# RWKV stage: reciprocal square roots by one GpSimd power instead of Newton rounds on VectorE, twelve state slots, reads eight steps behind

## The chip, the cores and the metric

The kernel runs on one core of a Trainium2 chip. A core has a matrix engine (TensorE, PE in the profile; its weight loads are PEld), VectorE (DVE), ScalarE (ACT), GpSimd (POOL) and a queue engine that issues transfers (SyncE, SP). Each engine works through its own list of instructions in order, and engines wait for each other through semaphores. The metric is device time in microseconds (us) of one execution.

## The reference

Four layers run one after another on four sequences of 512 tokens with 512 channels: a cross attention, two RWKV layers of 32 heads of 16 channels, and a latent attention. The change touches the two RWKV layers alone. One of them, cut to what matters:

```python
def _ln(x, w, b):
    m = jnp.mean(x, axis=-1, keepdims=True)
    v = jnp.mean((x - m) ** 2, axis=-1, keepdims=True)
    return (x - m) * jax.lax.rsqrt(v + EPS) * w + b

xa = _ln(x, ln1_w, ln1_b)
sx = shift(xa) - xa
# five mixes of xa and sx; from them w (decay), r, k, v, g
def step(s, inp):
    k_l, v_l, w_l, r_l = inp
    a = k_l[..., :, None] * v_l[..., None, :]
    out = jnp.einsum('bhs,bhst->bht', r_l, faaaa * a + s)
    return (a + w_l[..., None] * s, out)
_, outs = jax.lax.scan(step, s0, seq)
y = outs.transpose(1, 0, 2, 3)
gm = jnp.mean(y, axis=-1, keepdims=True)
gv = jnp.mean((y - gm) ** 2, axis=-1, keepdims=True)
y = ((y - gm) * jax.lax.rsqrt(gv + EPS)).reshape(B, L, C) * gn_w + gn_b
x = x + y * g @ Wo.T
xc = _ln(x, ln2_w, ln2_b)
# channel mix of xc with fWk, fWr, fWv, added to x
```

Three reciprocal square roots stand in it: two layer norms (one number for each token) and the norm of each head's output (one for each token and head).

## The kernel before

**Items and steps.** One item is one sequence in one RWKV layer; there are 8. Time lies along the free dimension: the state of one head row and value row j is a row of 512 tokens, so one step T is a scan over all 512 tokens for 128 (head, key) partitions and one value row. An item has 4 groups of 8 heads (g) with 16 value rows (j) each, which makes 64 steps, and 512 steps in all.

**What a step does.** TensorE spreads the values of two rows over the partitions (`spread`, L955) into one of two pairs of PSUM banks. VectorE multiplies that pair by the keys into `rw_kv` (L1101, for two steps at once) and scans (`tensor_tensor_scan`, L1107) with the decays into a slot of the ring `rw_S`. ScalarE puts the initial state into column 0 of four slots (`first`, L1262). GpSimd multiplies the slot by the receptance (L1374). TensorE sums over the keys of four steps at once (`read`, L966) into bank 4; four reads make one group's output.

**What a group then does** (`group`, ten steps): take bank 4 (TAKE_Y, with the product r*k on GpSimd, L1384), add the bonus term (COEF on TensorE and VectorE, L976 and L1131; ADD_Y on GpSimd, L1389), subtract the head's mean (CENTRE, L980), sum the squares (VAR, L985), form the reciprocal root on VectorE (VAR and NEWTON: a scaled copy L1136, a first guess by integer arithmetic L1120 and L1122, and three Newton rounds of L1112, L1114, L1116), turn and spread it (TURN_R, L990; SPREAD_R, L995 and L1147), scale (SCALE_Y, L1287) and gate (GATE_Y on GpSimd, L1394). The layer norms (`norm_rsqrt`) take the same rounds for 4 columns in the tile `rw_nstd`.

**Beside the steps** of an item run the front of the next item and the back of the item before: norm, turn (L1005), shifted difference `rw_sx` on GpSimd (L1412), its use on VectorE (`xx`, L1203; `ffn_mix`, L1190), small matmuls (`lora` L1050, `mix` L1039, evicted by L1217; `rank` L1057; `decay` L1065) and eight weight products of 16 matmuls each (`gemm`, L1029 and L1031; W_G's eviction is L1236, W_FV's L1233, W_O's L1229).

**The order.** `timeline()` writes one list of events; every engine walks the same list and does its share, so an engine's order is the list's order. For each step it puts, in this order: the spread of two steps later (even steps), `first` (every fourth step), the step itself (`recur`), the group steps that are due, the units of front and back that are ready within a budget, and the read. A read of steps 4a to 4a+3 stands at step 4a+5, and a group's ten steps stand `GROUP_AT` steps behind its last read. The group's variance stands at the steps 11, 27, 43 and 59 of an item, the rounds two and three one step later. A scan waits until the read of the step eight earlier (`SLOTS`) has emptied its slot. A spread waits for the kv product of two pairs earlier. All group and side results go through three PSUM banks in turn (`ring_bank`).

## Time and profile before

| | us |
|---|---|
| median of 3 runs | 4563.69 (4563.56 to 4566.95) |
| the profiled execution | 4561.62 |
| its span, from the first to the last instruction | 4559.8 |
| of it, the 512 steps (first scan to the end of the last) | 962.3 to 2938.9 |
| busy over the span: PE, DVE, POOL, ACT | 3818.1, 2979.0, 1633.6, 1462.1 |

Before 962.3 stand the first attention layer and the front of the first item, behind 2938.9 the back of the last item and the last layer. The page's chain of the work that ended last belongs to the last layer and says nothing on the steps; they are read from the busy time of stretches, the waits, and the timelines of single engines.

### The profile page before, as it was taken

The numbers are of one execution on the slowest core, as the hardware profiler recorded it, in microseconds if no ns is written. First come the engines' busy times: TensorE is split into PE (matmuls) and PEld (weight loads), VectorE is DVE, ScalarE is ACT, GpSimd is POOL, SyncE is SP. The second block draws the span as 40 slices with busy tenths as digits, with TensorE's granted clock in tenths as the row PEclk, the third lists the DMA queues.
The fourth block names the chain that finished last, engine by engine and source line by source line (L and its number), as shares of the span: only waits on it lengthen the run. The fifth ranks groups of instructions, "written<-read, shape, count | busy, mean of one in ns | idle before, by whom it ended". The sixth has DMA issues, their size and how long they took to land. (4 is left out here: it accounts for less than half of the span.)

```text
span 4559.8 us, 45695 instructions
## 1 busy us (share of the span) xinstructions
PE 3818.1 (84%) x15488; PEld 1833.4 (40%) x15488; DVE 2979.0 (65%) x4588; ACT 1462.1 (32%) x3020; POOL 1633.6 (36%) x1455
## 2 busy tenths in 40 slices
PE   6988989578887969878796985769999999989988
PEld 3544545233333423333333332324544544544543
DVE  4776868368997878888787889714812821840660
ACT  5675858111111211111121111103711720641550
POOL 1011010257756656575655655613202202201310
PEclk9999999788888979888897986779999999999999
DMA  5042240211011110101111010123113213212311
GB/s 138 10 90 41 59 80 1 75 37 37 19 37 56 56 64 28 49 35 42 50 46 56 28 60 15 46 114 118 46 64 109 61 46 120 58 57 76 85 45 37
DMA packets 89640, 261.61 MB, mean 57 GB/s; under 512 B 14272, under 2 KB 37696, under 8 KB 72512
## 3 DMA queue, kind: packets, MB, share of 16 engines
q1 hardware_dynamic: 68960, 211.72, 14.6%
q0 software_dynamic: 18432, 37.77, 3.5%
q10 hardware_dynamic: 2016, 9.19, 0.5%
q8 instruction: 124, 2.03, 0.2%
q14 instruction: 108, 0.88, 0.1%
HBM read 208.83 MB, written 49.81 MB: 57 GB/s over the span
## 5 line engine op out<-in xcount | busy, mean ns | idle before, releaser
L1374 POOL TENSOR_TENSOR rw_S<-rw_S,rw_recept 128x512 f32<-128x512 f32 x512 | 728.9, 1431 | 601.0 <-DVE rw_S L1107 545.2
L1107 DVE TENSOR_TENSOR_SCAN rw_S<-rw_decay,rw_s,rw_kv 128x512 f32<-128x512 f32 x512 | 819.3, 1618 | 9.0
L1031 PE MATMUL psum<-rw_xf,rw_w 128*128 128x512 f32 x1280 | 598.2, 617 | 11.0 <-DVE rw_xf L1217 6.4
L482 ACT ACTIVATE l_p<-l_nz,l_nmax 128x512 f32<-128x512 f32 x512 | 365.5, 716 | 63.7 <-DVE l_nmax L425 62.4
L1859 ACT ACTIVATE l_p<-l_nz,l_nmax 128x1024 f32<-128x1024 f32 x256 | 294.4, 1150 | 262.6 <-DVE l_nmax L1779 252.8
L1031 PEld LDWEIGHTS psum<-rw_xf,rw_w 128*128 128x128 f32 x1280 | 245.2, 197 | 322.8 <-issue 309.4
L303 PE MATMUL psum<-ident,l_p 128*128 128x128 f32 x2048 | 324.5, 283 | 47.5 <-ACT l_pT L471 43.8
L1637 PE MATMUL psum<-ident,l_p 128*128 128x128 f32 x2048 | 317.7, 287 | 40.7 <-ACT l_wv L1849 16.2
L425 DVE CUSTOM_DVE_ANT_0 l_nz<-psum,l_mask 128x512 f32<-128x512 f32 x512 | 331.1, 683 | 12.5 <-PE psum L313 8.7
L1101 DVE TENSOR_TENSOR rw_kv<-psum,rw_key 128x1024 f32<-128x1024 f32 x256 | 312.2, 1220 | 29.9 <-PE psum L955 20.3
L955 PE MATMUL psum<-rw_value_parts,rw_pick 32*128 32x512 f32 x1024 | 212.0, 497 | 139.1 <-DVE rw_kv L1101 136.5
L303 PEld LDWEIGHTS psum<-ident,l_p 128*128 128x128 f32 x2048 | 244.1, 144 | 201.5 <-ACT l_pT L471 114.6
L1637 PEld LDWEIGHTS psum<-ident,l_p 128*128 128x128 f32 x2048 | 232.1, 143 | 213.2 <-DVE l_wv L1761 53.7
L1779 DVE CUSTOM_DVE_ANT_0 l_nz<-psum,l_mb 128x1024 f32<-128x1024 f32 x256 | 310.2, 1214 | 3.0 <-PE psum L1650 3.0
L1894 POOL TENSOR_TENSOR l_parts<-l_part,l_parts 128x512 fp32r<-128x512 f32 x48 | 60.8, 1267 | 682.2 <-ACT l_parts L1842 682.2
L966 PE MATMUL psum<-rw_S,rw_places 128*32 128x512 f32 x1024 | 163.9, 713 | 156.0 <-POOL rw_S L1374 156.0
L1828 DVE TENSOR_TENSOR l_att<-psum,l_att 128x512 f32<-128x512 f32 x16 | 9.9, 683 | 420.6 <-PE psum L1719 420.6
L1418 POOL TENSOR_TENSOR rw_xf<-rw_xf,rw_xa 128x512 f32<-128x512 f32 x160 | 227.2, 1447 | 72.7 <-DVE rw_xf L1217 72.7
L313 PE MATMUL psum<-l_ks,l_qs 96*128 96x512 bf16 x512 | 203.6, 401 | 51.3 <-DMA l_qs<-q_parts 29.9
L1907 POOL DMA_DIRECT2D l_stack<-q_parts x192 | 97.2, 506 | 398.1 <-PE psum L1650 389.6
L955 PEld LDWEIGHTS psum<-rw_value_parts,rw_pick 32*128 32x128 f32 x1024 | 86.0, 208 | 348.5 <-DVE rw_kv L1101 184.5
L1711 PE MATMUL psum<-l_oT,l_m 128*128 128x512 f32 x512 | 222.5, 596 | 3.4 <-DVE l_oT L1821 3.4
(205 smaller groups left out, 6191.5 us busy)
## 6 DMA issues: line engine op xcount, KB each, us to landing
rw_w<-in_rw_w SPq DMA_DIRECT2D x64, 1024.0 KB, 4.8
l_stack<-k_parts POOLq DMA_DIRECT2D x192, 128.0 KB, 2.6
k_parts<-l_parts SPq DMA_DIRECT2D x32, 512.0 KB, 2.7
l_part<-in_l_m SPq DMA_DIRECT2D x32, 512.0 KB, 3.4
l_qs<-q_parts SPq DMA_DIRECT2D x96, 128.0 KB, 4.4
l_stack<-q_parts POOLq DMA_DIRECT2D x192, 64.0 KB, 2.3
rw_xf<-x_scratch SPq DMA_DIRECT2D x8, 1024.0 KB, 6.9
rw_x<-x_scratch SPq DMA_DIRECT2D x8, 1024.0 KB, 4.8
```

The costliest lines, as they stand in the source:

```text
L303: mm = pe_.transpose(ps[:, lt * P:(lt + 1) * P], pr[:, N % (3 * LT), s * P:(s + 1) * P], ident[:, :])
L425: dve_.tensor_tensor_reduce(out=nz[:, N % 3, :], in0=bank[N % 3], in1=mask[:, n % LT, :], scale=-1.0, scalar=3.0e38, op0=ALU.add, op1=ALU. ...
L482: act_.activation(pr[:, N % (3 * LT), :], nz[:, N % 3, :], ACT.Exp, scale=-1.0, bias=nmax[:, n:n + 1], accum_out=den[:, n:n + 1]).then_inc ...
L955: mm = pe_.matmul(bank[pair % 2 * 2 + jj % 2], pick[rows, jj // 4, :], value_parts[rows, g % 2, part, :], start=part == 0, stop=part == 1)
L1031: mm = pe_.matmul(ps, weight[:, k, m * P:(m + 1) * P], x[:, k, :], start=k == 0, stop=k == CT - 1)
L1101: dve_.tensor_tensor(kvb[:, :, :], psum[:, pair % 2 * 2 * BANK:(pair % 2 + 1) * 2 * BANK].rearrange("p (a l) -> p a l", a=2), side["key"][ ...
L1107: dve_.tensor_tensor_scan(S[:, T % SLOTS, 1:L + 1], side["decay"][:, g, :], kvb[:, T % 2, :], s0[:, item % B, g, j:j + 1], ALU.mult, ALU.a ...
L1374: pool_.tensor_tensor(S[:, T % SLOTS, 0:L], S[:, T % SLOTS, 0:L], sides[item % 2]["recept"][:, g, :], ALU.mult).then_inc(sem["rS_ready"], 1)
L1418: pool_.tensor_tensor(x, x, xa[:, c, 1:L + 1], ALU.add).then_inc(sem["mixed"], 1)
L1637: mm = pe_.transpose(ps[:, lt * P:(lt + 1) * P], pr[:, (h * LT + lt) % (2 * LT), s * P:(s + 1) * P], ident[:, :])
L1779: dve_.tensor_tensor_reduce(out=nz[:, n % 2, :], in0=psum[:, (n % 2) * 2 * BANK:(n % 2 + 1) * 2 * BANK], in1=mb[:, :], scale=-1.0, scalar= ...
L1859: act_.activation(pr[:, n % (2 * LT), :], nz[:, n % 2, :], ACT.Exp, scale=-1.0, bias=nmax[:, n:n + 1], accum_out=den[:, n:n + 1]).then_inc ...
```

## The change

1. The Newton rounds (`newton`, `guess`) are gone. For a group, ScalarE copies the variance out of PSUM with scale and bias (`group_variance`), and GpSimd raises it to the power -0.5 (`RSTD`, an elementwise `pow` of two SBUF tiles, 128x32). For a layer norm, VectorE stops after the aggregate, ScalarE adds the epsilon (`norm_shifted`), GpSimd takes the power (`norm_rstd`, 128x4), and VectorE scales.
2. The ring `rw_S` has 12 slots for 8, and a read stands at step 4a+8 for 4a+5.
3. The ten group steps stand at other distances from the last read, and with the later read each comes two to three steps later: the variance and the power at the steps 14, 30, 46 and 62 of an item. The units of front and back stay at the steps they had.

```diff
-SLOTS = 8
+SLOTS = 12
+READ_LAG = 8
-TAKE_Y, COEF, ADD_Y, CENTRE, VAR, NEWTON, TURN_R, SPREAD_R, SCALE_Y, GATE_Y = range(GROUP_STEPS)
-GROUP_AT = (1, 5, 5, 8, 10, 11, 14, 15, 16, 16)
+TAKE_Y, COEF, ADD_Y, CENTRE, VAR, RSTD, TURN_R, SPREAD_R, SCALE_Y, GATE_Y = range(GROUP_STEPS)
+GROUP_AT = (1, 5, 5, 8, 10, 10, 13, 14, 15, 15)
...
     def reads(self, at):
-        if at >= 5 and (at - 5) % 4 == 0 and (at - 5) // 4 < ITEMS * NREC // 4:
-            a = (at - 5) // 4
+        if at >= READ_LAG and (at - READ_LAG) % 4 == 0 and (at - READ_LAG) // 4 < ITEMS * NREC // 4:
+            a = (at - READ_LAG) // 4
...
-        return ACT_TAKES if e[3] in (CENTRE, TURN_R) else DVE_TAKES
+        return ACT_TAKES if e[3] in (CENTRE, VAR, TURN_R) else DVE_TAKES
...
-            def newton(y, u, v):
-                chain.settle()
-                chain.step(dve_.scalar_tensor_tensor(u, y, -0.5, y, ALU.mult, ALU.mult))
-                chain.settle()
-                chain.step(dve_.scalar_tensor_tensor(u, u, 1.0, v, ALU.mult, ALU.mult))
-                chain.settle()
-                return dve_.scalar_tensor_tensor(y, u, 1.5, y, ALU.add, ALU.mult)
...
-                elif step == VAR:
-                    tile = ("group", item, g, VAR)
-                    dve_.wait_ge(sem["ring_mm"], counts("ring_mm", *tile))
-                    dve_.tensor_scalar(v, bank[5 + counts.tile[tile] % 3][:, 0:LT * HPT], 1.0 / RS, 1e-5, ALU.mult,
-                                       ALU.add).then_inc(sem["ring_dve"], 1)
-                    dve_.wait_ge(sem["ring_dve"], counts("ring_dve", *tile))
-                    guess(y, u, v)
-                    chain.step(newton(y, u, v))
-                elif step == NEWTON:
-                    chain.step(newton(y, u, v))
-                    newton(y, u, v).then_inc(sem["rstd_ready"], 1)
...
                     for m in range(LT):
-                        chain.step(dve_.bn_aggr(mv[:, m, :], stats[:, m, :]))
-                    chain.settle()
-                    chain.step(dve_.tensor_scalar_add(v, mv[:, :, 1], 1e-5))
-                    guess(y, u, v)
-                elif n == 1:
-                    chain.step(newton(y, u, v))
-                    chain.step(newton(y, u, v))
-                else:
-                    chain.step(newton(y, u, v))
-                    chain.settle()
+                        aggregated = dve_.bn_aggr(mv[:, m, :], stats[:, m, :])
+                    aggregated.then_inc(sem["norm_variance"], 1)
+                elif n == 2:
+                    dve_.wait_ge(sem["norm_rstd"], counts("norm_rstd", where, item))
...
-                if a >= 2:
-                    act_.wait_ge(sem["read_mm"], counts("read_mm", a - 2))
+                slot = 4 * a % SLOTS
+                if 4 * a >= SLOTS:
+                    act_.wait_ge(sem["read_mm"], counts("read_mm", a - SLOTS // 4))
...
+            def group_variance(e):
+                item, g, _ = e[1:]
+                act_.wait_ge(sem["ring_mm"], counts("ring_mm", *e))
+                if item or g:
+                    before = item * CT + g - 1
+                    act_.wait_ge(sem["rstd_ready"], counts("rstd_ready", before // CT, before % CT))
+                act_.activation(rstd[:, 0, :], bank[5 + counts.tile[e] % 3][:, 0:LT * HPT], ACT.Copy,
+                                scale=1.0 / RS, bias=1e-5).then_inc(sem["ring_act"], 1)
+
+            def norm_shifted(e):
+                where, item = e[:2]
+                act_.wait_ge(sem["norm_variance"], counts("norm_variance", where, item))
+                if counts("norm_rstd", where, item) > 1:
+                    act_.wait_ge(sem["norm_rstd"], counts("norm_rstd", where, item) - 1)
+                act_.activation(nstd[:, 0, :], mv[:, :, 1], ACT.Copy, bias=1e-5).then_inc(sem["norm_shifted"], 1)
...
+                elif step == RSTD:
+                    pool_.wait_ge(sem["ring_act"], counts("ring_act", "group", item, g, VAR))
+                    if item or g:
+                        before = item * CT + g - 1
+                        pool_.wait_ge(sem["ring_mm"], counts("ring_mm", "group", before // CT, before % CT, TURN_R))
+                    pool_.tensor_tensor(rstd[:, 1, :], rstd[:, 0, :], exponent[:, :], ALU.pow).then_inc(sem["rstd_ready"], 1)
...
+            def norm_rstd(e):
+                where, item = e[:2]
+                pool_.wait_ge(sem["norm_shifted"], counts("norm_rstd", where, item))
+                if counts("norm_rstd", where, item) > 1:
+                    pool_.wait_ge(sem["norm_scaled"], counts("norm_rstd", where, item) - 1)
+                pool_.tensor_tensor(nstd[:, 1, :], nstd[:, 0, :], exponent[:, 0:LT], ALU.pow).then_inc(sem["norm_rstd"], 1)
```

VectorE, around the first variance of an item, beside the small matmuls of the next item's front (L1136 to L1116 are the scaled copy, the guess and a round; L1101 is the kv product, L1107 the scan, listed under the name of its instruction family), before:

```order
L1101 TENSOR_TENSOR rw_kv<-psum,rw_key 128x1024
L1107 SCALAR_TENSOR_TENSOR rw_S<-rw_decay,rw_s,rw_kv 128x512 x2
L1136 TENSOR_SCALAR rw_rstd<-psum 128x32
L1120 TENSOR_SCALAR rw_rstd<-rw_rstd 128x32
L1122 TENSOR_SCALAR rw_rstd<-rw_rstd 128x32
L1112 SCALAR_TENSOR_TENSOR rw_rstd<-rw_rstd 128x32
L1114 SCALAR_TENSOR_TENSOR rw_rstd<-rw_rstd 128x32
L1116 SCALAR_TENSOR_TENSOR rw_rstd<-rw_rstd 128x32
L1101 TENSOR_TENSOR rw_kv<-psum,rw_key 128x1024
L1107 SCALAR_TENSOR_TENSOR rw_S<-rw_decay,rw_s,rw_kv 128x512
```

Two more rounds of three rows follow there, and then the eviction L1217 of the next four mix tiles. The same place after (L1104 is the kv product, L1110 the scan, L1119 the coefficient's eviction, L1187 the mix eviction):

```order
L1119 TENSOR_TENSOR rw_ta<-psum,rw_value 128x512
L1187 SCALAR_TENSOR_TENSOR rw_xf<-psum,rw_vec,rw_sx 128x512 x3
L1104 TENSOR_TENSOR rw_kv<-psum,rw_key 128x1024
L1110 SCALAR_TENSOR_TENSOR rw_S<-rw_decay,rw_s,rw_kv 128x512 x2
L1104 TENSOR_TENSOR rw_kv<-psum,rw_key 128x1024
L1110 SCALAR_TENSOR_TENSOR rw_S<-rw_decay,rw_s,rw_kv 128x512
L1187 SCALAR_TENSOR_TENSOR rw_xf<-psum,rw_vec,rw_sx 128x512 x4
```

The twelve rows between the scans are gone, and the four evictions follow the scan; the coefficient's eviction has come in between the mix evictions.

GpSimd, at the border of two items, around the four shifts (`rw_sx`) of the next front, before (L1374 the step's product, L1394 the gate, L1384 r*k):

```order
L1374 TENSOR_TENSOR rw_S<-rw_S,rw_recept 128x512 x5
L1394 TENSOR_TENSOR rw_recept<-rw_recept,rw_gate 128x512
L1374 TENSOR_TENSOR rw_S<-rw_S,rw_recept 128x512
L1384 TENSOR_TENSOR rw_ta<-rw_recept,rw_key 128x512
L1409 COPY rw_xa<-rw_prev 128x4
L1412 TENSOR_TENSOR rw_sx<-rw_xa 128x512 x4
```

And after (L1433 the power of a layer norm, L1386 that of a group, L1365 the step's product, L1391 the gate, L1375 r*k):

```order
L1365 TENSOR_TENSOR rw_S<-rw_S,rw_recept 128x512
L1433 TENSOR_TENSOR rw_nstd<-rw_nstd,rw_exponent 128x4
L1365 TENSOR_TENSOR rw_S<-rw_S,rw_recept 128x512
L1386 TENSOR_TENSOR rw_rstd<-rw_rstd,rw_exponent 128x32
L1365 TENSOR_TENSOR rw_S<-rw_S,rw_recept 128x512 x4
L1406 COPY rw_xa<-rw_prev 128x4
L1409 TENSOR_TENSOR rw_sx<-rw_xa 128x512 x4
L1365 TENSOR_TENSOR rw_S<-rw_S,rw_recept 128x512
L1391 TENSOR_TENSOR rw_recept<-rw_recept,rw_gate 128x512
L1365 TENSOR_TENSOR rw_S<-rw_S,rw_recept 128x512 x2
L1375 TENSOR_TENSOR rw_ta<-rw_recept,rw_key 128x512
```

Gate and r*k have moved behind the shifts, and two powers stand ahead of them.

TensorE, at the same border, from the last gemm (L1029) to the next front's first gemm (L1050), before (L966 read, L990 TURN_R, L995 SPREAD_R, L1005 turn, L976 coefficient):

```order
L1029 MATMUL psum<-rw_w,rw_xa 128x512 x4
L966 MATMUL psum<-rw_S,rw_places 32x512 x4
L955 MATMUL psum<-rw_value_parts,rw_pick 128x512 x4
L990 MATMUL psum<-ident,rw_rstd 32x128
L955 MATMUL psum<-rw_value_parts,rw_pick 128x512 x4
L995 MATMUL psum<-rw_rT,rw_rowsel 128x128 x4
L966 MATMUL psum<-rw_S,rw_places 32x512 x4
L955 MATMUL psum<-rw_value_parts,rw_pick 128x512 x4
L1005 MATMUL psum<-ident,rw_xf 128x128 x16
L955 MATMUL psum<-rw_value_parts,rw_pick 128x512 x4
L966 MATMUL psum<-rw_S,rw_places 32x512 x4
L955 MATMUL psum<-rw_value_parts,rw_pick 128x512 x4
```

The coefficient L976 follows there, and then L1050. After (L1032 gemm, L969 read, L958 spread, L988 variance, L993 TURN_R, L998 SPREAD_R, L1008 turn):

```order
L1032 MATMUL psum<-rw_w,rw_xa 128x512 x4
L969 MATMUL psum<-rw_S,rw_places 32x512 x4
L958 MATMUL psum<-rw_value_parts,rw_pick 128x512 x4
L988 MATMUL psum<-rw_headrow,rw_ta 128x8 x4
L958 MATMUL psum<-rw_value_parts,rw_pick 128x512 x4
L969 MATMUL psum<-rw_S,rw_places 32x512 x4
L993 MATMUL psum<-ident,rw_rstd 32x128
L958 MATMUL psum<-rw_value_parts,rw_pick 128x512 x4
L998 MATMUL psum<-rw_rT,rw_rowsel 128x128 x4
L1008 MATMUL psum<-ident,rw_xf 128x128 x16
L958 MATMUL psum<-rw_value_parts,rw_pick 128x512 x4
```

The variance has moved behind the last gemm, TURN_R and SPREAD_R stand closer to the turn, and the coefficient has moved behind the next gemm. Further on, the variance at step 14 and the TURN_R that uses it, at step 17, have the first two units of W_K between them; between step 30 and step 33 it is two units of W_O.

## Rows read from the trace of the kernel before

**Rows 1.** Busy us (and instructions) by item: start:end, length, PE, PEld, DVE, ACT, POOL, PEclk, DMA.

```profile
1689.00:1951.90 262.90, 216.11 (x700) 91.08 (x700) 218.35 (x245) 45.49 (x89) 160.09 (x119) 0.88 0.12 44
...
2734.20:2938.90 204.70, 137.64 (x468) 56.58 (x468) 185.72 (x191) 23.13 (x54) 132.02 (x92) 0.73 0.10 36
```

**Rows 2.** The same columns for one period of 262.9 us, in four stretches.

```profile
1859.30:1887.40 28.10, 14.13 (x50) 6.46 (x51) 27.52 (x28) 3.84 (x8) 13.09 (x12) 0.58 0.06 25
1887.40:1935.60 48.20, 48.20 (x144) 20.21 (x146) 27.46 (x29) 6.79 (x14) 28.08 (x21) 1.00 0.17 66
1935.60:2010.30 74.70, 45.36 (x152) 19.35 (x152) 66.48 (x84) 8.85 (x18) 49.28 (x38) 0.75 0.12 43
2010.30:2122.20 111.90, 108.36 (x362) 45.02 (x360) 96.94 (x108) 26.07 (x50) 69.57 (x49) 1.00 0.12 41
```

**Rows 3.** TensorE's waits in all steps: us in total, times, longest.

```profile
PE psum L966 <- POOL rw_S L1374: 149.6, 32, 10.3
PE psum L955 <- DVE rw_kv L1101: 136.5, 34, 10.5
```

**Rows 4.** Durations of single lines, ns min/median/max: scan, GpSimd's product, a Newton row.

```profile
L1107 DVE TENSOR_TENSOR_SCAN rw_S<-rw_decay,rw_s,rw_kv x512: 1251/1425/2405, 962.3 to 2937.6; 128x512 f32<-128x512 f32 x171
...
L1374 POOL TENSOR_TENSOR rw_S<-rw_S,rw_recept x512: 1082/1268/2195, 963.8 to 2939.7; 128x512 f32<-128x512 f32 x171
...
L1114 DVE SCALAR_TENSOR_TENSOR rw_rstd<-rw_rstd x96: 191/191/1192, 1052.9 to 2960.8; 128x32 f32<-128x32 f32 x96
```

**Rows 5.** Instructions on `rw_rstd` by item: length, PE, PEld, DVE busy, then PEclk, DMA.

```profile
1689.00:1951.90 262.90, 1.10 (x4) 0.38 (x4) 23.32 (x48) 0.88 0.12 44
...
2734.20:2938.90 204.70, 1.48 (x4) 0.41 (x4) 23.07 (x48) 0.73 0.10 36
```

**Rows 6.** Durations of a small GpSimd copy and of a ScalarE copy, ns min/median/max.

```profile
L1409 POOL COPY rw_xa<-rw_prev x16: 186/188/1126, 850.6 to 2967.1; 128x4 f32<-128x4 f32 x16
...
L1284 ACT ACTIVATE rw_rT<-psum x32: 250/267/268, 1060.1 to 2961.8; 32x128 f32<-32x128 f32 x32
```

**Rows 7.** VectorE's timeline at the norm: start, us, line, operation, count.

```profile
1936.76 0.19 DVE L1116 SCALAR_TENSOR_TENSOR rw_rstd<-rw_rstd 128x32 f32<-128x32 f32 x1
...
1940.38 0.17 DVE L1168 TENSOR_SCALAR rw_nstd<-rw_mv 128x4 f32<-128x4 f32 x1
...
1942.06 0.14 DVE L1112 SCALAR_TENSOR_TENSOR rw_nstd<-rw_nstd 128x4 f32<-128x4 f32 x1
...
1944.90 1.91 DVE L1179 TENSOR_SCALAR rw_xf<-rw_xf,rw_mv,rw_nstd 128x512 f32<-128x512 f32 x4
```

**Rows 8.** TensorE's timeline behind it; in brackets its wait and what ended it.

```profile
1948.00 0.79 PE L955 MATMUL psum<-rw_value_parts,rw_pick 32*128 32x512 f32 x2 [10.53 <-DVE rw_kv L1101]
...
1955.44 3.67 PE L1005 MATMUL psum<-ident,rw_xf 128*128 128x128 f32 x16
...
1969.71 1.94 PE L966 MATMUL psum<-rw_S,rw_places 128*32 128x512 f32 x8 [9.92 <-POOL rw_S L1374]
...
1974.59 7.94 PE L1050 MATMUL psum<-rw_xf,rw_w 128*128 128x512 f32 x16
...
2007.42 2.08 PE L1039 MATMUL psum<-rw_tm,rw_w 128*128 128x512 f32 x2 [6.51 <-DVE rw_xf L1217]
```

**Rows 9.** GpSimd's timeline in the same stretch.

```profile
1957.28 1.28 POOL L1394 TENSOR_TENSOR rw_recept<-rw_recept,rw_gate 128x512 f32<-128x512 f32 x1
...
1961.67 1.26 POOL L1384 TENSOR_TENSOR rw_ta<-rw_recept,rw_key 128x512 f32<-128x512 f32 x1
...
1963.14 4.93 POOL L1412 TENSOR_TENSOR rw_sx<-rw_xa 128x512 f32<-128x512 f32 x4
```

**Rows 10.** VectorE's timeline: first row of the variance, first eviction behind the rounds.

```profile
1997.36 0.16 DVE L1136 TENSOR_SCALAR rw_rstd<-psum 128x32 f32<-128x32 f32 x1
...
2006.62 2.06 DVE L1217 SCALAR_TENSOR_TENSOR rw_xf<-psum,rw_vec,rw_sx 128x512 f32<-128x512 f32 x3
```

**Rows 11.** TensorE's timeline in the 28.1 us stretch: the read there.

```profile
1880.08 1.94 PE L966 MATMUL psum<-rw_S,rw_places 128*32 128x512 f32 x8 [8.49 <-POOL rw_S L1374]
```

More of the change, by code:

```diff
@@ L711, in timeline @@
     last = ITEMS * NREC
-    for T in range(last, last + 6):
+    for T in range(last, last + READ_LAG + 1):
         order.reads(T)
-    for T in range(last + 6, last + 30):
+    for T in range(last + READ_LAG + 1, last + 30):
         order.group_steps(T)
@@ L746, in __init__ @@
             elif kind == "group":
-                signal = {TAKE_Y: "y_taken", ADD_Y: "y_summed", NEWTON: "rstd_ready", SCALE_Y: "y_scaled", GATE_Y: "gated"}.get(e[3])
+                signal = {TAKE_Y: "y_taken", ADD_Y: "y_summed", RSTD: "rstd_ready", SCALE_Y: "y_scaled", GATE_Y: "gated"}.get(e[3])
                 if signal:
@@ L754, in __init__ @@
                 self.count("low_ready", *e[1:])
-            elif kind == "rsqrt" and e[3] == 2:
-                self.count("norm_scaled", *e[:2])
+            elif kind == "rsqrt":
+                self.count(("norm_variance", "norm_rstd", "norm_scaled")[e[3]], *e[:2])
             elif kind in ("ffn_mix", "xx"):
@@ L815, in rwkv @@
         rT = sb("rw_rT", [LT * HPT, P])
-        rstd = sb("rw_rstd", [P, 3, LT * HPT])
+        rstd = sb("rw_rstd", [P, 2, LT * HPT])
         stats = sb("rw_stats", [P, LT, 6])
         mv = sb("rw_mv", [P, LT, 2])
-        nstd = sb("rw_nstd", [P, 3, LT])
+        nstd = sb("rw_nstd", [P, 2, LT])
+        exponent = sb("rw_exponent", [P, LT * HPT])
         pick = sb("rw_pick", [P, 4, P], F32R)
@@ L882, in setup @@
             chain.step(dve_.memset(tmb[:, :], 0.0))
+            chain.step(dve_.memset(exponent[:, :], -0.5))
             chain.step(dve_.memset(dT[:, :], 0.0))
@@ L1108, in recur @@
                                         s0[:, item % B, g, j:j + 1], ALU.mult, ALU.add).then_inc(sem["state_ready"], 1)
-            def newton(y, u, v):
-                chain.settle()
-                chain.step(dve_.scalar_tensor_tensor(u, y, -0.5, y, ALU.mult, ALU.mult))
-                chain.settle()
-                chain.step(dve_.scalar_tensor_tensor(u, u, 1.0, v, ALU.mult, ALU.mult))
-                chain.settle()
-                return dve_.scalar_tensor_tensor(y, u, 1.5, y, ALU.add, ALU.mult)
-            def guess(y, u, v):
-                chain.settle()
-                chain.step(dve_.tensor_single_scalar(u.bitcast(I32), v.bitcast(I32), 1, ALU.arith_shift_right))
-                chain.settle()
-                chain.step(dve_.tensor_scalar(y.bitcast(I32), u.bitcast(I32), -1.0, float(0x5F3759DF), ALU.mult, ALU.add))
             def group(e):
@@ L1126, in group @@
                 side = sides[item % 2]
-                v, y, u = (rstd[:, i, :] for i in range(3))
                 if step == COEF:
@@ L1161, in norm_rsqrt @@
                 x = xw if where == "back" else xn
-                v, y, u = (nstd[:, i, :] for i in range(3))
                 if n == 0:
@@ L1178, in norm_rsqrt @@
                     for m in range(LT):
-                        scaled = dve_.tensor_scalar(xn[:, m, :], x[:, m, :], mv[:, m, 0:1], y[:, m:m + 1], ALU.subtract, ALU.mult)
+                        scaled = dve_.tensor_scalar(xn[:, m, :], x[:, m, :], mv[:, m, 0:1], nstd[:, 1, m:m + 1], ALU.subtract, ALU.mult)
                     scaled.then_inc(sem["norm_scaled"], 1)
@@ L1259, in first @@
                 item, g, r = a // 16, a // 4 % CT, a % 4
-                if a >= 2:
-                    act_.wait_ge(sem["read_mm"], counts("read_mm", a - 2))
-                act_.activation(S[:, a % 2 * 4:a % 2 * 4 + 4, 0], s0[:, item % B, g, 4 * r:4 * r + 4],
+                slot = 4 * a % SLOTS
+                if 4 * a >= SLOTS:
+                    act_.wait_ge(sem["read_mm"], counts("read_mm", a - SLOTS // 4))
+                act_.activation(S[:, slot:slot + 4, 0], s0[:, item % B, g, 4 * r:4 * r + 4],
                                 ACT.Copy).then_inc(sem["s0_put"], 1)
@@ L1350, in act @@
                     split(e)
+                elif e[0] == "group" and e[3] == VAR:
+                    group_variance(e)
                 elif e[0] == "group":
                     group(e)
+                elif e[2:4] == ("rsqrt", 1):
+                    norm_shifted(e)
                 elif e[2:3] == ("turn",):
@@ L1437, in pool @@
                     group(e)
+                elif e[2:4] == ("rsqrt", 1):
+                    norm_rstd(e)
                 elif e[2:3] == ("turn",):
```

4 lines of the change are left out of this document (1 added, 3 removed).

## The prediction

> **What bounds the kernel now.** I read the busy time by item first. The stage that the change touches runs 8 items of 64 steps; the first has no back and the last no front beside it, the six between do the same work, and one stands for them: 262.9 us, with VectorE busy 218.35, TensorE 216.11 and GpSimd 160.09. The last item takes 204.7 [rows 1]. No engine is full over an item, so I cut one period into four stretches [rows 2]. In two of them (48.2 and 111.9 us) TensorE is busy all or nearly all of the time at a granted clock of 1.00: there TensorE is the bound, and what VectorE saves is worth nothing. In the other two (28.1 and 74.7 us) TensorE is busy 14.13 and 45.36 us at 0.58 and 0.75, and waits about 43 us. Only these 103 us of each item can shrink.
>
> Then the waits. TensorE waits 149.6 us for GpSimd's products (L966, the reads) and 136.5 us for VectorE to empty a pair of banks (L955) [rows 3]. Both stand behind VectorE's scans, so they are two faces of one lateness. Last the durations. A scan takes 1.25 us at best, 2.41 at worst, a Newton row of 32 columns 0.19 or 1.19, and a GpSimd multiply 1.08 to 2.20 [rows 4]: the slow cases are longer by one operation of the other engine. So operations with two SBUF inputs on VectorE and GpSimd's multiplies do not overlap; one stands until the other is through. The Trainium skill says this in "SBUF — State Buffer", section "Who interferes with whom": the shared port pair is an exclusive lock, held for the whole instruction. By that rule, with which the rows agree, the power would hold up a scan for its whole length, since it reads two SBUF tiles.
>
> **What goes.** Twelve VectorE rows for each group (48 for an item: 23.32 us in a middle item, 23.07 in the last [rows 5]) and twelve for each layer norm. Unblocked, a group's twelve would be about 12 x 0.19 = 2.3 us instead of 5.8; the rest is GpSimd work that goes on meanwhile and stays. So a removed row is not worth its duration.
>
> **What comes.** ScalarE gets a copy of 32 or 4 columns: 0.27 or 0.20 us by its nearest row, 0.27 for a 32x128 copy [rows 6]; it idles through most of the stage, so I take nothing beyond the handoff. GpSimd gets one power of 32 columns for each group (P) and one of 4 for each norm (p). The trace before has no power. Below, P is bounded by GpSimd's cheapest row, 0.19 us for a copy of 4 columns [rows 6]; above, by nothing sharp. A multiply costs 1.08/512 = 2.1 ns a column [rows 4]; if a power is some twenty such passes (the removed sequence had eleven arithmetic steps), 32 columns cost 1.3 us and something fixed. I take P = 1.5 and p = 0.3, nearest to one whole multiply, and keep 0.2 and 10 as ends of P. The Trainium skill, "GPSIMD Engine Reference", section "Performance versus the Vector engine", calls GpSimd about half as fast as VectorE on elementwise work; by that alone, with 0.19 us for the Newton row, P would be near 0.4 (an estimate) and the sum below 140 us instead of 117. No row here shows it.
>
> **The sum, for one middle item.** I follow the chain through the two open stretches.
>
> (a) Norm ahead of the turn. VectorE evicts the last tile of the gemm only after its late group rows, at 1936.95 [rows 7]; TensorE was done with it at 1935.6, the end of the full stretch [rows 2]: with the handoff to VectorE, 1.2 us. Three norm rows from 1940.38 take 0.6, and nine Newton rows from 1942.06 to 1944.90 take 2.84 [rows 7]. In their place VectorE waits for the multiply that is queued ahead of the power on GpSimd (1.3; it stood among the nine before as well), for p and for a handoff of 0.1. ScalarE's copy lies beside the scan between. Net 1.2 + 0.6 + 2.8 - 1.4 - p = 3.2 - p.
>
> (b) From the scaled norm (its rows end at 1946.8 [rows 7]) to the next gemm (L1050 at 1974.59 [rows 8]). To the turn at 1955.44 it is 8.6 us now. After: the kv product, the scan and the multiply of the step in which the power stands (1.2 + 1.3 + 1.2), the power, TURN_R and its copy (0.7), SPREAD_R (2.1 at the lower clock; both ran in idle time before), and some 1.4 of scans and handoffs between: 7.9 + P. From the turn to the gemm it is 19.2 us now. GpSimd's gate product and its r*k product, 1.28 and 1.26 us, stand ahead of the four shifts at 1963.14 [rows 9]; the order now puts both behind them. The coefficient matmul, about 2 us at the lower clock, moves behind the gemm. So 14.7. TensorE's read, which waits 9.92 us in between, finds its products long made, but that alone is worth little: the next spread needs the kv product that VectorE makes right after the same late scan. Net 27.8 - 22.6 - P = 5.2 - P.
>
> (c) TensorE waits 6.51 us at 2007.42 [rows 8] for evictions that stand behind twelve Newton rows from 1997.36 to 2006.62 [rows 10], 6.8 us without the kv product and the scan between them. The coefficient's eviction (0.7) and its and the centring matmul (1.0 each) move in, and a multiply or two that went on beside the Newton rows now stands against a scan: of 6.5 I take 5.
>
> (d) The 28.1 us stretch. Its longest wait, 8.49 us of the read at 1880.08 [rows 11], goes by name. But the kv product that the next spread waits for still stands behind the eight ffn_mix rows, and one power, one SPREAD_R and one centring step come into the stretch. Between 0 and 8.5 I take 2.5 - P, for the gate's eviction, the turn and its shifts, which no longer stand behind two rounds of Newton rows.
>
> (e) In the long full stretch TensorE still waits 3.5 us (111.9 less 108.36 [rows 2]), mostly for evictions behind Newton rows; I take 2. One variance and one centring step leave the full stretches for the open ones, where they are counted: 1. Net 3.
>
> Together 18.9 - 2P - p = 15.6 us; six items 94. The powers at steps 14 and 30 are hidden by TensorE's full stretches: between the variance and TURN_R the order keeps two gemm units (at step 14, W_K). GpSimd waits there for the variance copy and has its multiplies queued behind that wait; reads eight steps behind and twelve slots take this up. If that cover failed, it would cost P for each of twelve such powers, 18 us.
>
> The first and last item leave TensorE idle (138 of 204.7 us busy [rows 1]); VectorE bounds them, with the multiplies that stand against its scans. The removed rows there are 23 us and one norm's; unblocked they are 4 x 2.3 + 2 = 11. I take 16, nearer to the lower end, since the blocked part is GpSimd's. Each power costs its length: 16 - 4P = 10, so 20 for both. Setup and tail have one chain each of unblocked rows: 3. Sum 94 + 20 + 3 = 117 us. The profiled execution took 4561.6 (its span 4559.8 and 1.8 around it), 2 below the median: 4563.7 - 117 = **4446 us**.
>
> **Rivals.** *The power is long.* The sum is 149 - 20P - 6p; with p = P/5 it is nothing at P = 7.0 us, and beyond that slower: at P = 10 it gives 4563.7 + 63 = 4627. For it: no row bounds a power, and at the turn TensorE waits for it behind everything. Against it: GpSimd's other rows are all near 1 us. 0.13. *The time comes back.* What was blocked during the Newton rows blocks scans instead, and GpSimd, waiting for the variance, hands its products over late: then about half, 4563.7 - 58 = 4505. For it: GpSimd's multiplies already stretch to 2.20 us. 0.14. *More than the sum.* With shorter waits the clock falls less often; of the 45.36 us busy at 0.75, 6 us for each item would come back, and with P = 0.2: 144 + 36 = 180, 4384. For it: the granted clock is 1.00 where TensorE doesn't wait [rows 2]. 0.12. *No change.* Reads wait less, but the kv waits (L955) grow by the same, and P takes what (a) and (c) gave: within 9 us of 4563.7. 0.06. The forecast has 0.55.
>
> **How the numbers follow.** 0.2% (9 us) is about what a measurement here tells from no change. Faster by more: forecast, half and more than the sum, 0.81; within it 0.06; slower 0.13. The range must reach the half case (4505) and P near 6 (4545) above, and the lower case (4384) below: 4385 to 4545 leaves out the long power and part of the lucky case, under 0.2.
>
> **What would show it.** Power rows on GpSimd near 1.5 and 0.3 us; 15 to 16 us less for each middle item; TensorE's wait behind the evictions of L1217 gone; the gap between the last gemm and the turn (10.53 to the first spread before [rows 8]) at about 7; L966's wait near nothing while L955's keeps most of its size; the full stretches as long as before. A power above 4 us, or TURN_R waiting for it more than 3 us in the full stretches, would prove the sum wrong.

## The result: 46 us faster, where 117 were forecast

| | before | after |
|---|---|---|
| median, us | 4563.88 | 4517.66 |
| range of the runs, us | 4563.56 to 4566.95 | 4516.0 to 4518.37 |
| span of the profiled execution, us | 4559.8 | 4516.6 |

The ratio is 0.9897, with a 95% interval of 0.9880 to 0.9914. The time lies in the stated range, and the sign was right. The size was not: the gain is 40% of the forecast.

### The profile page after: what moved, and what is told of

Same layout as the page of the kernel before. It is cut to its first block and busy times, and to the rows that moved or that the text cites. A ratio compares the mean times of both kernels' runs of the same rounds, so it can differ in the third digit from the quotient of the medians.

```text
span 4516.6 us, 45281 instructions
## 1 busy us (share of the span) xinstructions
PE 3837.0 (85%) x15488; PEld 1838.0 (41%) x15488; DVE 2782.5 (62%) x4013; ACT 1468.5 (33%) x3068; POOL 1876.8 (42%) x1503
## 5 line engine op out<-in xcount | busy, mean ns | idle before, releaser
L1365 POOL TENSOR_TENSOR rw_S<-rw_S,rw_recept 128x512 f32<-128x512 f32 x512 | 727.1, 1434 | 355.5 <-DVE rw_S L1110 314.0
L1110 DVE TENSOR_TENSOR_SCAN rw_S<-rw_decay,rw_s,rw_kv 128x512 f32<-128x512 f32 x512 | 831.3, 1647 | 9.1
L1034 PE MATMUL psum<-rw_xf,rw_w 128*128 128x512 f32 x1280 | 609.3, 626 | 6.5 <-DVE rw_xf L1160 4.7
L1104 DVE TENSOR_TENSOR rw_kv<-psum,rw_key 128x1024 f32<-128x1024 f32 x256 | 312.3, 1220 | 66.9 <-PE psum L958 57.6
L958 PE MATMUL psum<-rw_value_parts,rw_pick 32*128 32x512 f32 x1024 | 211.4, 495 | 150.8 <-DVE rw_kv L1104 145.9
L1415 POOL TENSOR_TENSOR rw_xf<-rw_xf,rw_xa 128x512 f32<-128x512 f32 x160 | 246.1, 1563 | 53.0 <-DVE rw_xf L1187 53.0
L508 POOL TENSOR_TENSOR l_rest<-l_qf,l_parts 128x512 f32<-128x512 f32 x20 | 23.4, 1168 | 492.0 <-ACT l_parts L461 492.0
L1725 PE MATMUL psum<-l_part,l_p 128*128 128x512 f32 x512 | 220.8, 593 | 3.1 <-ACT l_p L1891 3.1
```

Source lines behind the costliest of these rows:

```text
L1034: mm = pe_.matmul(ps, weight[:, k, m * P:(m + 1) * P], x[:, k, :], start=k == 0, stop=k == CT - 1)
L1104: dve_.tensor_tensor(kvb[:, :, :], psum[:, pair % 2 * 2 * BANK:(pair % 2 + 1) * 2 * BANK].rearrange("p (a l) -> p a l", a=2), side["key"][ ...
L1110: dve_.tensor_tensor_scan(S[:, T % SLOTS, 1:L + 1], side["decay"][:, g, :], kvb[:, T % 2, :], s0[:, item % B, g, j:j + 1], ALU.mult, ALU.a ...
L1365: pool_.tensor_tensor(S[:, T % SLOTS, 0:L], S[:, T % SLOTS, 0:L], sides[item % 2]["recept"][:, g, :], ALU.mult).then_inc(sem["rS_ready"], 1)
L1725: mm = pe_.matmul(bank[m], h1[2 * q + k][:, m * P:(m + 1) * P], m2s[q % 2][:, k, :], start=q == 0 and k == 0, stop=q == MT // 2 - 1 and k ...
```

## The profile after

TensorE's waits over the recurrent stage: engine and line that waits, what it waited for, us in total, times, longest (L993 is TURN_R, L958 the spread, L969 the read, L1042 the mix product). First two rows of before that [rows 3] do not show (L990 is TURN_R there, L1039 the mix product), then after.

```profile
PE psum L990 <- DVE rw_rstd L1116: 36.6, 12, 5.1
PE psum L1039 <- DVE rw_xf L1217: 36.1, 8, 6.5
```

```profile
PE psum L993 <- POOL rw_rstd L1386: 151.4, 25, 12.8
PE psum L958 <- DVE rw_kv L1104: 145.9, 42, 11.9
PE psum L969 <- POOL rw_S L1365: 15.3, 2, 13.6
PE psum L1042 <- DVE rw_xf L1187: 3.8, 3, 2.1
```

Of the 149.6 us that the read waited before [rows 3], 15.3 are left; the spread's wait has its old size, as forecast. TURN_R, which waited 36.6 us for the Newton rounds, now waits 151.4 us for the power (157.3 with the last wait, behind the last scan); the mix product's 36.1 us for evictions are down to 3.8. The durations of single lines tell why (GpSimd's group power, its layer-norm power, VectorE's scan; ns min/median/max):

```profile
L1386 POOL TENSOR_TENSOR rw_rstd<-rw_rstd,rw_exponent x32: 5420/5437/6355, 1060.2 to 2912.3; 128x32 f32<-128x32 f32 x32
...
L1433 POOL TENSOR_TENSOR rw_nstd<-rw_nstd,rw_exponent x16: 997/1017/1952, 851.2 to 2943.1; 128x4 f32<-128x4 f32 x16
...
L1110 DVE TENSOR_TENSOR_SCAN rw_S<-rw_decay,rw_s,rw_kv x512: 1251/1656/2366, 961.7 to 2884.9; 128x512 f32<-128x512 f32 x171
```

P is 5.4 us and p 1.0, where 1.5 and 0.3 were taken. The 28 columns between the two cost 158 ns each, which is 75 times the 2.1 ns of a multiply [rows 4]; the forecast had guessed twenty.

The stretches of one period, cut within 1 us of the places in [rows 2] (length; busy us of PE, PEld, DVE, ACT, POOL; PEclk, DMA share, GB/s):

```profile
1839.61:1865.90 26.29, 13.77 (x59) 7.15 (x60) 24.98 (x20) 3.62 (x9) 23.80 (x15) 0.61 0.06 26
1865.90:1913.36 47.46, 47.46 (x135) 18.98 (x138) 24.42 (x19) 8.36 (x17) 27.56 (x22) 1.00 0.17 67
1913.36:1978.87 65.51, 46.03 (x159) 19.48 (x160) 56.23 (x56) 9.13 (x20) 54.40 (x37) 0.79 0.13 48
1978.87:2094.09 115.22, 111.83 (x354) 45.89 (x352) 85.05 (x80) 24.99 (x51) 85.18 (x53) 0.97 0.12 40
```

The open stretches have become shorter, the long full one longer. Cut at exactly the same matmuls in every kernel, with the third stretch divided at the end of the layer norm's turn, a period reads as follows (us; the names of the runs are those of the experiments below; this is the third of five such periods between two middle items; the second, fourth and fifth are within 2 us of it in each stretch, while in the first the 28 us stretch is up to 6 us longer and e1's fourth stretch 3 us shorter):

| | 28 us stretch | full | gemm to end of turn | to the first decay product | long full |
|---|---|---|---|---|---|
| before | 29.1 | 48.0 | 23.5 | 51.2 | 111.0 |
| after | 26.3 | 47.5 | 25.8 | 39.7 | 115.2 |
| e1 multiply for power | 26.3 | 47.5 | 23.0 | 43.2 | 109.2 |
| e2 power twice | 32.3 | 47.6 | 31.2 | 42.2 | 126.6 |
| e4 ring alone | 28.5 | 47.4 | 27.0 | 42.9 | 111.3 |
| e5 turn two later | 24.8 | 48.2 | 18.9 | 46.9 | 110.1 |
| e8 places alone | 29.5 | 47.1 | 27.0 | 39.9 | 111.1 |

Why the long full stretch grew stands in its rows. GpSimd's timeline first: the variance copy had ended at 1984.59, and the power came behind two multiplies. Then TensorE's timeline, with the wait in brackets, and three pieces of the stretch with the granted clock (PEclk stands behind GpSimd's busy time: 1.00, 0.50, 1.00).

```profile
1986.05 3.23 POOL L1365 TENSOR_TENSOR rw_S<-rw_S,rw_recept 128x512 f32<-128x512 f32 x2
1989.24 6.35 POOL L1386 TENSOR_TENSOR rw_rstd<-rw_rstd,rw_exponent 128x32 f32<-128x32 f32 x1
```

```profile
1991.62 1.07 PE L969 MATMUL psum<-rw_S,rw_places 128*32 128x512 f32 x8
1995.73 0.37 PE L993 MATMUL psum<-ident,rw_rstd 128*32 128x128 f32 x1 [3.05 <-POOL rw_rstd L1386]
1995.90 6.48 PE L1034 MATMUL psum<-rw_xf,rw_w 128*128 128x512 f32 x8
```

```profile
1989.20:1994.90 5.70, 3.48 (x17) 0.97 (x15) 3.66 (x3) 0.70 (x2) 5.70 (x2) 1.00 0.00 0
1994.90:2001.70 6.80, 5.97 (x8) 2.56 (x9) 0.00 (x0) 0.27 (x1) 5.24 (x5) 0.50 0.00 0
2001.70:2094.09 92.39, 92.16 (x299) 37.76 (x297) 71.36 (x71) 17.13 (x37) 63.91 (x42) 1.00 0.15 50
```

The two units of W_K, a spread and a read keep TensorE busy from 1983.89 to 1992.68. But the power begins 4.65 us after the variance copy and takes 6.35 us (0.9 more than the median), to 1995.59, so TensorE stands for 3.05 us. Then the granted clock is 0.50 (1.2 of 2.4 GHz) for 6.8 us, in which gemm matmuls go at half speed: 3.4 us more. By this count a wait of 3.05 us has cost about 6.5. The whole stretch, 115.2 us, is 6.0 longer than in e1 and 5.1 longer than in e5, the two runs of the table in which the power no longer holds TensorE there; the second and fourth period have 113.7 with the same wait, so 4 to 6 us is the safer figure.

The end of the stage has changed too. TensorE after the last scan, before (the scan starts at 2937.62) and after (2884.89):

```profile
2940.86 1.93 PE L966 MATMUL psum<-rw_S,rw_places 128*32 128x512 f32 x8 [6.42 <-POOL rw_S L1374]
...
2961.36 0.37 PE L990 MATMUL psum<-ident,rw_rstd 128*32 128x128 f32 x1 [2.84 <-DVE rw_rstd L1116]
...
2967.29 1.19 PE L1029 MATMUL psum<-rw_w,rw_recept 128*128 128x512 f32 x1 [3.06 <-POOL rw_recept L1394]
```

```profile
2893.53 1.93 PE L969 MATMUL psum<-rw_S,rw_places 128*32 128x512 f32 x8 [13.62 <-POOL rw_S L1365]
2895.40 0.40 PE L993 MATMUL psum<-ident,rw_rstd 128*32 128x128 f32 x1
...
2917.90 0.37 PE L993 MATMUL psum<-ident,rw_rstd 128*32 128x128 f32 x1 [5.89 <-POOL rw_rstd L1386]
...
2923.82 1.19 PE L1032 MATMUL psum<-rw_w,rw_recept 128*128 128x512 f32 x1 [3.06 <-POOL rw_recept L1391]
```

From the last scan to the first W_O matmul it was 29.7 us and is 38.9. The last read waits for a multiply that stands behind the power of group 2, and for group 3 TensorE waits 5.89 us where the unblocked Newton chain took 2.84. Nothing else runs there, so what a power takes shows in full: the last read comes 5.4 us later after the last scan, and TURN_R waits 3.05 us longer.

## The experiments

All times are medians against runs of the kernel before on the same chip (4562.0 to 4564.7 us); differences are from those, and no interval of a ratio is wider than 0.35% in all.

**e1. A multiply in the power's place**

```diff
-pool_.tensor_tensor(rstd[:, 1, :], rstd[:, 0, :], exponent[:, :], ALU.pow)
+pool_.tensor_tensor(rstd[:, 1, :], rstd[:, 0, :], exponent[:, :], ALU.mult)
```

> The changed kernel, with the group's power on GpSimd (128x32) replaced by one multiply of the same two tiles, so the reciprocal root of the heads is not computed; all else, the layer norms' power too, stays. Theory L (length): the forecast was short because a group's power takes 5.43 us and not 1.5, and TensorE waits for it at TURN_R. Then with about 0.2 us in its place the forecast's sum holds again: 149 - 20 x 0.2 - 6 x 1.0 = 139 us less than before, and the tail loses some 6 of it: 4415 to 4445 us; TURN_R's wait falls from 151 to under 30 us. Theory B (the time comes back): the removed rows were worth only half, whatever the power takes; TURN_R's wait goes to the kv product (L958) instead, and the time stays at 4490 to 4518 us.

4441.8 us, 122.9 less than before (ratio 0.9715 to 0.9744): theory L. The rows are the multiply's duration, and TensorE's waits:

```profile
L1386 POOL TENSOR_TENSOR rw_rstd<-rw_rstd,rw_exponent x32: 244/252/1177, 1058.3 to 2842.7; 128x32 f32<-128x32 f32 x32
```

```profile
PE psum L958 <- DVE rw_kv L1104: 176.0, 52, 11.9
PE psum L993 <- POOL rw_rstd L1386: 44.6, 16, 7.1
```

TURN_R's wait falls by 113 us (from 157.3 over the same window), more than the 76 us of time, since 30 of it goes over to the spread. From scan to scan the six middle items take 40.5 us less than in the changed kernel (20 of them in the first two), the first item 8, the last 14.5, and the tail 10. By the table a middle period gains in the long full stretch alone (109.2 for 115.2). In the two open stretches together the power costs nothing: the 28 us stretch is equal, and what the power adds ahead of the turn is given back behind it.

**e2. Two powers in a row**

```diff
-rstd = sb("rw_rstd", [P, 2, LT * HPT])
+rstd = sb("rw_rstd", [P, 3, LT * HPT])
...
+pool_.tensor_tensor(rstd[:, 2, :], rstd[:, 0, :], exponent[:, :], ALU.pow)
 pool_.tensor_tensor(rstd[:, 1, :], rstd[:, 0, :], exponent[:, :], ALU.pow)
```

> The changed kernel, with each group's power carried out twice in a row on GpSimd (the first into a spare tile). Theory L: a power costs about its length at 20 of its 32 places, so 5.43 us more each give 4517.7 + 109 = 4627 us, and up to 4660 if the four full-stretch powers with little cover count as well; TURN_R's wait rises from 151 to about 260 us or more. Theory B: most of the second power is hidden beside VectorE's work as the first is, under 50 us more: below 4568 us.

4713.3 us, 196 more than the changed kernel and above both theories' numbers (theory L's highest was 4660). That is 6.1 us for each of the 32, more than the power's length. The long full stretch takes the most:

```profile
2072.51:2199.12 126.61, 114.43 (x353) 46.88 (x352) 82.92 (x80) 24.87 (x51) 94.06 (x54) 0.93 0.10 36
```

TURN_R waits 4.8 and 7.0 us in it, and PEclk is 0.93. From a multiply to one power (5.2 us longer) each of the 32 costs 2.4 us (76/32); from one power to two (5.4 us longer) it costs 6.1. Up to some length the power is hidden, and beyond it the fall of the clock adds to the wait.

**e3. The power alone**

```diff
-SLOTS = 12
-READ_LAG = 8
-GROUP_AT = (1, 5, 5, 8, 10, 10, 13, 14, 15, 15)
+SLOTS = 8
+READ_LAG = 5
+GROUP_AT = (1, 5, 5, 8, 10, 11, 14, 15, 16, 16)
```

> The power as in the changed kernel, but eight slots, reads five steps behind and the old distances of the group steps (variance at +10, power at +11, TURN_R at +14). It tells the power from the ring. If the gain comes from the Newton rows that left VectorE, the time is within 15 us of the changed kernel: 4505 to 4533 us. If ring and places make the gain, the power that stands on TensorE's path (5.4 us for 2.8 us of unblocked Newton rows) makes it slower than before: 4570 to 4620 us, and the reads (L969) wait as before, some 150 us.

4534.8 us, 29.8 less than before, 2 us outside the first expectation and far from the second. The reads wait as before:

```profile
PE psum L969 <- POOL rw_S L1365: 159.8, 37, 10.5
PE psum L993 <- POOL rw_rstd L1386: 120.0, 22, 9.3
PE psum L958 <- DVE rw_kv L1104: 74.0, 15, 10.7
...
PE psum L1042 <- DVE rw_xf L1187: 6.6, 6, 2.8
```

**e4. Ring and places alone, Newton rounds kept.** The kernel before with the changed kernel's three constants, and the reads, the slots of `first` and the end of the list made from them (the constants alone are shown):

```diff
-SLOTS = 8
-GROUP_AT = (1, 5, 5, 8, 10, 11, 14, 15, 16, 16)
+SLOTS = 12
+READ_LAG = 8
+GROUP_AT = (1, 5, 5, 8, 10, 10, 13, 14, 15, 15)
```

> The kernel before with twelve slots, reads eight steps behind and the group steps at the changed kernel's distances; the Newton rounds stay on VectorE. The forecast held that reads which wait less are worth little alone, since the kv product stands behind the same scans: 4545 to 4564 us, the reads' wait gone, the kv product's (L955) grown. The rival: ring and places carry the gain, 4500 to 4525 us. If the blocks are only moved, within 9 us of 4564.

4517.6 us, 47.1 less: as fast as the changed kernel, with every Newton row still on VectorE. The rival is right. So on top of ring and places the power brings nothing, and alone it brings 30: the two gains do not add.

```profile
PE psum L956 <- DVE rw_kv L1102: 234.6, 70, 13.4
PE psum L991 <- DVE rw_rstd L1117: 58.3, 17, 7.0
PE psum L967 <- POOL rw_S L1376: 13.0, 2, 11.3
...
PE psum L1040 <- DVE rw_xf L1218: 3.8, 3, 2.1
```

The read's wait is gone here too, and 98 of the 137 us that it loses stand at the spread instead. One reason why the gains do not add stands in the rows: the mix product's wait for evictions behind the Newton rows (36.1 us before) goes in either run, to 6.6 in e3, where the rows are gone, and to 3.8 here, where they have moved away. It can be won only once.

**e8. Places alone, with eight slots and reads five steps behind**

```diff
-GROUP_AT = (1, 5, 5, 8, 10, 11, 14, 15, 16, 16)
+GROUP_AT = (4, 8, 8, 11, 13, 13, 16, 17, 18, 18)
```

> The kernel before (Newton rounds, eight slots, reads five steps behind), with the group steps three steps later (two for the second and third round), so that they stand where the changed kernel has them. It tells the places from the ring, which together gave 47 us without the power. If the gain came from what was moved (gate and r*k products behind the shifts, norm away from the variance), 4515 to 4535 us, with the reads' wait still some 150 us. If it came from the slack that twelve slots and late reads give, 4550 to 4570 us.

4524.9 us, 38.0 less. One tuple of numbers makes four fifths of the gain of e4, with the read's wait nearly whole (133.0 us). The stretch from the last gemm is 66.9 us for 74.8. GpSimd's timeline shows the mechanism: the four shifts now stand ahead of gate (L1394) and r*k (L1384), where [rows 9] had them behind.

```profile
1951.36 4.93 POOL L1412 TENSOR_TENSOR rw_sx<-rw_xa 128x512 f32<-128x512 f32 x4
1956.25 1.54 POOL L1374 TENSOR_TENSOR rw_S<-rw_S,rw_recept 128x512 f32<-128x512 f32 x1
1957.75 1.72 POOL L1394 TENSOR_TENSOR rw_recept<-rw_recept,rw_gate 128x512 f32<-128x512 f32 x1
```

TensorE begins the next gemm (L1050) 9.3 us after the turn's end, at 1960.95, where it was 15.5. Of the 11.3 us that the table gains behind the turn these are 6.2; the rest goes with the mix product's wait, in all steps 36.1 us before and 2.8 here; 3.5 are lost ahead of the turn. What each moved step earns by itself was not separated. The slack of twelve slots is worth the other 9 us, though it takes away 120 us of reads' waits.

**e5. TURN_R to GATE_Y two steps later**

```diff
-GROUP_AT = (1, 5, 5, 8, 10, 10, 13, 14, 15, 15)
+GROUP_AT = (1, 5, 5, 8, 10, 10, 15, 16, 17, 17)
```

> The changed kernel with TURN_R, SPREAD_R, SCALE_Y and GATE_Y two steps later (distances 15, 16, 17, 17 for 13, 14, 15, 15). Theory L: the power costs because TensorE stands at TURN_R for it (157 us in all, 21 in a middle item) and because its clock falls after such a wait in a full stretch; two more steps cover the waits of groups 2 and 3 of an item (5.8 and 3.1 us) and part of group 1's 12.3: TURN_R's wait below 90 us, 8 to 12 us less for each middle item, 4440 to 4475 us. Theory B: the spread and the kv product behind TURN_R stand behind the same late scans, so the wait goes over to L958: 4500 to 4530 us.

4468.1 us: 94.8 less than before, 50 less than the changed kernel. Theory L, although 88 of the 139 us that TURN_R gives up go to the spread, as theory B has it:

```profile
PE psum L958 <- DVE rw_kv L1104: 233.8, 51, 13.0
PE psum L993 <- POOL rw_rstd L1386: 17.9, 6, 5.9
```

```profile
1949.06:2059.19 110.13, 108.99 (x353) 44.34 (x352) 84.68 (x80) 24.75 (x51) 84.30 (x54) 1.00 0.12 43
```

The long full stretch is back at clock 1.00 and 110.1 us.

**e11. The same shift with Newton rounds** (e4 with the last four distances 15, 16, 17, 17).

> Newton rounds on VectorE, twelve slots, reads eight steps behind, the changed kernel's places, and TURN_R to GATE_Y two steps later. With the power the shift was worth 50 us, since the power has no cover at TURN_R. If the shift serves the power's length, Newton rounds gain less from it, for TURN_R waits only 58 us there: 4490 to 4515 us, and the power is then the better of the two by 25 to 45 us. If the shift serves the order alone, Newton gains the same 50 us: 4460 to 4475 us.

4520.0 us, against 4517.6 without the shift: nothing, and 5 us above the upper expectation. TURN_R's 58 us of wait go, and the spread waits 316.8 us. The shift is thus a cover for the power and no gain of order. With it, the power beats Newton rounds by 52 us; without it, by nothing.

**e6. Coefficient to power earlier as well**

```diff
-GROUP_AT = (1, 5, 5, 8, 10, 10, 13, 14, 15, 15)
+GROUP_AT = (1, 4, 4, 6, 8, 8, 15, 16, 17, 17)
```

> As the run with TURN_R two steps later, and the coefficient, centring, variance and power one to two steps earlier (distances 1, 4, 4, 6, 8, 8, 15, 16, 17, 17): seven steps between power and TURN_R for three. Theory L: nearly all of TURN_R's wait goes in the middle items (below 40 us in all), and the time comes near that of the multiply in the power's place: 4430 to 4455 us. Theory B: 4500 us or more; the coefficient and centring products come too early for GpSimd and TensorE waits for them instead.

4502.6 us, 34 worse than e5: theory B's number, though TURN_R waits 5.9 us in all, as theory L had it. The coefficient and centring products wait 32.5 us (e5: 19.0), and the spread 274.6 (e5: 233.8), so most of the loss is not where theory B put it. More cover alone is not better; why the kv products come later here stays open.

**e7, e9, e10, e12. No power: square root on ScalarE, reciprocal on VectorE**

```diff
-act_.activation(rstd[:, 0, :], bank[5 + counts.tile[e] % 3][:, 0:LT * HPT], ACT.Copy,
-                scale=1.0 / RS, bias=1e-5).then_inc(sem["ring_act"], 1)
+act_.activation(rstd[:, 0, :], bank[5 + counts.tile[e] % 3][:, 0:LT * HPT], ACT.Sqrt,
+                scale=1.0 / RS, bias=epsilon[:, :]).then_inc(sem["ring_act"], 1)
...
-pool_.tensor_tensor(rstd[:, 1, :], rstd[:, 0, :], exponent[:, :], ALU.pow).then_inc(sem["rstd_ready"], 1)
+dve_.reciprocal(rstd[:, 1, :], rstd[:, 0, :]).then_inc(sem["rstd_ready"], 1)
...
-GROUP_AT = (1, 5, 5, 8, 10, 10, 13, 14, 15, 15)
+GROUP_AT = (1, 5, 5, 8, 10, 12, 13, 14, 15, 15)    # e7
+GROUP_AT = (1, 5, 5, 8, 10, 12, 15, 16, 17, 17)    # e9
+GROUP_AT = (1, 5, 5, 8, 10, 11, 15, 16, 17, 17)    # e10
```

> The changed kernel with the group's power replaced: ScalarE takes the square root in place of its scaled copy of the variance, VectorE takes one reciprocal of 128x32 two steps behind it. Theory L (the power's length is the loss): VectorE's row costs about 0.2 us as one Newton row did, ScalarE has idle time, so the time is near that with a multiply in the power's place, 4435 to 4465 us. The rival: the step becomes dear on ScalarE (a change of its function table before and after, which delays the evictions), 4480 us or more.

> The kernel with ScalarE's square root and VectorE's reciprocal in the power's place, and TURN_R, SPREAD_R, SCALE_Y and GATE_Y two steps later. If TensorE's stand at TURN_R is what costs, both changes add up: the 118 us of TURN_R's wait in the run without the shift go, a good third of it becomes wait for the kv product, 4400 to 4430 us. If the two cures are the same cure (a wait moved to L958), within 15 us of 4452.

> As the run before it in this list, with the reciprocal one step behind the variance instead of two. If VectorE then reaches the reciprocal before ScalarE's root is there, its scans wait: 5 to 20 us more than that run. If the variance is there in time, TURN_R has one step more of cover: the same or up to 10 us less.

e7 takes 4452.4 us (110.5 less than before), e9 4444.1 (119.0), e10 4435.8 (127.3). In e7 the reciprocal, the root and the change of ScalarE's function table take

```profile
L1128 DVE RECIPROCAL rw_rstd<-rw_rstd x32: 319/326/352, 1059.4 to 2848.5; 128x32 f32<-128x32 f32 x32
```

```profile
L1275 ACT ACTIVATE rw_rstd<-psum,rw_epsilon x32: 287/287/288, 1049.5 to 2848.1; 128x32 f32<-128x32 f32 x32
L1275 ACT ACT_TABLE_LOAD  x27: 1283/1283/1283, 1046.1 to 2817.1; - x27
```

0.33, 0.29 and 1.28 us each. The 27 table loads take 34.6 us of ScalarE, and still the time is theory L's. TURN_R waits 117.7 us in e7, for a reciprocal queued two steps behind; e9 removes that and gains only 8, since it goes to the spread: the second expectation. The earlier reciprocal of e10 gains 8 more.

e12 treats the layer norms in the same way, so that no power is left.

> As the kernel with the square root, the reciprocal one step behind it and TURN_R two steps later, and the layer norms take root and reciprocal in the same way, so that no power is left. The norm's power takes 1.0 us at 16 places, and GpSimd reaches it behind a product of the recurrence. If this stands on the path between a norm and its turn, 1.0 to 2.3 us less at each of 14 norms: 4404 to 4422 us. If another wait (the kv product of the step) sets the turn there, or ScalarE's change of table takes the gain back, 4428 to 4445 us.

4419.1 us, 142.9 less than before (ratio 0.9671 to 0.9703) and 16.7 less than e10: the first expectation. This is the fastest version, 3.1% below the kernel before.

## Why the prediction was wrong, step by step

| step, one middle item | forecast | same formula, P = 5.43, p = 1.0 | measured |
|---|---|---|---|
| (a) and (b) up to the turn | 2.1 | -2.5 | -2.3 |
| (b) turn to the next gemm | 4.5 | 4.5 | 7.4 |
| (c) mix evictions | 5 | 5 | 4.2 |
| (d) 28 us stretch | 1.0 | -2.9 | 2.8 |
| (e) full stretches | 3 | 3 | -3.7 |
| sum | 15.6 | 7.1 | 8.4 |
| six middle items, scan to scan | 94 | 42 | 40.8 |
| first and last item | 20 | -11 | 11.2 |
| setup and tail | 3 | 3 | -8.8 |
| all | 117 | 34 | 43 (of the span) |

The period of 8.4 us stands for five of the six middle items (6.6 to 10.3 us less); the first of them is 1.0 us longer than before.

**The term that failed is the value of P.** It was taken at 1.5 us by twenty passes of a multiply and is 5.43, still inside the bounds of 0.2 and 10. With the measured P and p the forecast's own formula gives 4529 us, 12 above the result; for e1 (P = 0.25) it gives 4426, 16 below. That the totals come so near is in part luck, for the formula charges the power in the wrong places. In a middle item it takes 2P in the open stretches, 10.4 us more for the power than for e1's multiply, and nothing in the full ones; measured, the open stretches take 0.7 us less with the power and the long full one 6.0 more. The first and last item were to pay 41 us more and pay 23, the tail nothing and pays 10. So the size of P failed first, and the steps (d) and (e) and the tail failed in where it is paid. The sign of being wrong that the prediction named (a power above 4 us, a TURN_R wait above 3 us in a full stretch) came out as written. But the formula is a line where the cost is bent: for e2 (P = 10.9) it gives 4638, and 4713 was measured.

**(a) and (b) up to the turn** were right but for P: from the last gemm to the turn it was 19.8 us and is 22.2, 0.2 off the formula with the measured P. **(b) behind it and (c)** were right in mechanism; e8 shows that the order alone earns nearly all of them (11.3 us behind the turn's end, where the whole change has 11.5), with the Newton rounds still there. The prediction did not say that they would stay without the power, and so did not see that the moved steps carry the gain.

**(d)** failed on the good side. It put the power's whole length on the path; but VectorE's eight ffn_mix rows run beside it, and the kv product behind them would hold the next spread nearly as long: it begins 19.4 us into the stretch, and with a multiply 19.0. The stretch is 26.3 us long in both.

**(e)** failed on the bad side, 6.7 us an item. The prediction had the powers at steps 14 and 30 hidden by gemm units. At step 30 this holds: TURN_R doesn't wait there from the third item to the seventh. At step 14 it is 3.05 us short, and the halved clock brings the loss to 4 to 6. The price named for a failed cover was the power's length and left out the clock.

**First and last item** were to pay each power in full, since VectorE bounds them and a two-input operation on GpSimd was thought to stop the scans. It doesn't (below): e1 saves 34 us there (16 - 4P gives 30 with its short operation), and the eight long powers take 23 of it, 2.8 us each. **The tail** was not followed at all: two powers with nothing beside them cost 9.5 us. It is the power and not the late read, for e4, in the same order, takes 1622.6 us from the start of the last scan to the end, and the kernel before 1622.2.

**Rivals.** The half case has nearly the right time (4505) and the wrong reason. The scans do become longer, a median of 1.66 us for 1.43, but in e1, with all the Newton rows gone and a short operation in their place, it is 1.72 us and the gain is 123 us; so it was not contention that took it. The long power was the right mechanism, with its point of decision at 7.0; the true power lies between. That reads waiting less is worth little alone was right: 9 us.

## What to carry to other kernels

An instruction that the trace has never shown wants a price before a forecast hangs on it: replace it by a cheap one and double it, since the cost of a wait is bent. A chain taken off a busy engine is worth only what its substitute does not take back on the path to the next waiter, so the substitute's consumer has to move with it (50 us here, for two steps). And where one change alters arithmetic and order together, forecast the order alone: here a tuple of numbers, changed alone, brings 38 us, and the whole change 46.
